# Node features in two halves: the second layer's first product as one 512-column matmul per tile in place of two of 256

## The edit

The lower half of the second features is written right behind the higher one (column 256 in place of 258 of a tile's row), and one matmul of 512 moving columns takes both, which fills a PSUM bank with two separate sums. ScalarE's instruction stays as it is: it reads the sum of the higher halves. VectorE's one instruction per strip becomes two: the first scales the first sum and takes off what ScalarE wrote, into a float32 work tile, the second scales the second sum and adds the work tile.

```diff
@@ tensor_program
-                    for part in range(2):
-                        ins = e.matmul(ps[:, bank, 0:D], counts[:, a, :], feat[:, a, part * LOW:part * LOW + D],
-                                       start=a == 0 and part == 0, stop=a == NT - 1 and part == 1)
+                    ins = e.matmul(ps[:, bank, 0:2 * D], counts[:, a, :], feat[:, a, 0:2 * D], start=a == 0, stop=a == NT - 1)
                 ins.then_inc(s_p1, 1)
@@ vector_program
             for s in range(NS):
-                vector_rest(e, s, NS + s, 6 + s % 2)
+                vector_both_rest(e, s, v, settle)
@@
+        def vector_both_rest(e, s, v, settle):
+
+            sums, inv = ps[0:SROWS, 6 + s % 2, :], binv[0:SROWS, s:s + 1]
+            e.wait_ge(s_high, NS + s + 1)
+            if s >= 2:
+                e.wait_ge(s_rest, NS + s - 1)
+            e.scalar_tensor_tensor(out=work[0:SROWS, s % 2, :], in0=sums[:, 0:D], scalar=inv, in1=ef[0:SROWS, s, 0:D],
+                                   op0=ALU.mult, op1=ALU.subtract).then_inc(vstep, v.one())
+            settle()
+            e.scalar_tensor_tensor(out=ef[0:SROWS, s, LOW:LOW + D], in0=sums[:, D:2 * D], scalar=inv, in1=work[0:SROWS, s % 2, :],
+                                   op0=ALU.mult, op1=ALU.add).then_inc(s_rest, 1)
@@ vector_first_layer
-            e.tensor_tensor(feat[:, a, LOW:LOW + D], work[:, 1, :], feat[:, a, 0:D], ALU.subtract).then_inc(s_feat2, 1)
+            e.tensor_tensor(feat[:, a, D:2 * D], work[:, 1, :], feat[:, a, 0:D], ALU.subtract).then_inc(s_feat2, 1)
```

## The computation

```python
def _hypergraph_conv(x, hei, W, b, num_nodes, num_edges):
    src = hei[0]
    he = hei[1]
    xw = x @ W.T
    ...
    edge_feat = b_inv[:, None] * jax.ops.segment_sum(xw[src], he, num_segments=num_edges)
    out = d_inv[:, None] * jax.ops.segment_sum(edge_feat[he], src, num_segments=num_nodes)
    return out + b
out = _hypergraph_conv(x, hyper_edge_index, W1, b1, N_NODES, N_HYPEREDGES)
out = _prelu(out, prelu_a)
out = _hypergraph_conv(out, hyper_edge_index, W2, b2, N_NODES, N_HYPEREDGES)
```

## Where the time went without the edit

| | before |
| --- | --- |
| time, median of 3 runs | 1094.64 us (1093.5 to 1095.98) |
| profiled execution: time, span | 1094.05 us, 1092.2 us |
| PE busy, mean granted clock | 960.2 us (88%), 0.937 |
| DVE, ACT busy | 637.7 us, 394.9 us |
| L936, the matmuls of the change | 1250 of 128x256, 140.1 us busy |
| stretch of L936 | 482.6 to 622.7 us from the span's start |

### Its profile

The page is one execution under the profiler, slowest core; times in us unless marked ns, Lnnn a source line. Parts: engine busy times, 40 slices in busy tenths (PEclk is TensorE's granted clock), DMA queues, the critical chain, the costliest instruction groups (busy, mean ns, idle before and its releaser), DMA issues. The chain is left out here.

```text
span 1092.2 us, 21993 instructions
## 1 busy us (share of the span) xinstructions
PE 960.2 (88%) x8293; PEld 757.7 (69%) x8293; DVE 637.7 (58%) x1705; ACT 394.9 (36%) x705; POOL 250.1 (23%) x296
## 2 busy tenths in 40 slices
PE   4788999999997999999999999999982599999930
PEld 1667898898896888878888755555661377777720
DVE  8776778778870565460000014567678577776736
ACT  6576778877761011110000013223332133333310
POOL 2200000000000111110000002445556466565510
PEclk9799999999998999999999999999885799999975
DMA  8643655654446778664444635455533122222256
GB/s 277 202 168 140 224 206 210 231 211 187 174 179 222 252 256 274 232 257 149 149 151 151 214 121 197 150 164 189 177 122 113 47 83 84 80 84 84 76 164 212
DMA packets 95894, 187.46 MB, mean 172 GB/s; under 512 B 6946, under 2 KB 70946, under 8 KB 95530
## 3 DMA queue, kind: packets, MB, share of 16 engines
q1 hardware_dynamic: 73850, 125.37, 32.6%
q0 software_dynamic: 18272, 56.14, 15.4%
q10 hardware_dynamic: 3664, 4.47, 1.3%
HBM read 109.07 MB, written 76.88 MB: 170 GB/s over the span
## 5 line engine op out<-in xcount | busy, mean ns | idle before, releaser
L973 PE MATMUL ps<-region 128*128 128x257 f16 x1250 | 165.2, 273 | 0.0
L999 PE MATMUL ps<-ef,blocks 125*128 125x257 f16 x1250 | 140.7, 274 | 7.4 <-DMA blocks<-counts_dst_side 7.4
L1018 PE MATMUL ps<-blocks,ef 125*128 125x512 f16 (+2 forms) x700 | 142.5, 365 | 1.1 <-DVE ef L1407 1.1
L936 PE MATMUL ps<-region 128*128 128x256 f16 x1250 | 140.1, 274 | 2.0 <-issue 2.0
L999 PEld LDWEIGHTS ps<-ef,blocks 125*128 125x128 f16 x1250 | 122.5, 98 | 25.6 <-issue 7.6
L936 PEld LDWEIGHTS ps<-region 128*128 128x128 f16 x1250 | 122.8, 98 | 19.3 <-issue 2.2
L973 PEld LDWEIGHTS ps<-region 128*128 128x128 f16 x1250 | 115.1, 98 | 12.1
L678 ACT ACTIVATE region<-ps 128x500 f16<-128x500 f32 (+1 forms) x175 | 95.6, 546 | 63.0 <-PE ps L907 61.2
L1018 PEld LDWEIGHTS ps<-blocks,ef 125*128 125x128 f16 x700 | 69.6, 101 | 68.8 <-issue 4.3
L1237 DVE TENSOR_TENSOR blocks<-edge_cols,iota_h 128x1024 f16<-128x1024 f16 (+1 forms) x175 | 109.3, 625 | 0.0
L907 PE MATMUL ps<-blocks 128*128 128x125 f16 x1250 | 101.4, 220 | 8.8 <-DVE blocks L1237 6.5
(11 more groups left out here) (251 smaller groups left out, 1236.3 us busy)
## 6 DMA issues: line engine op xcount, KB each, us to landing
ounts_src_side_then_rows<-region SPq DMA_DIRECT2D x25, 800.0 KB, 4.5
counts_dst_side<-region SPq DMA_DIRECT2D x25, 800.0 KB, 3.3
region<-ounts_src_side_then_rows SPq DMA_DIRECT2D x25, 800.0 KB, 4.5
blocks<-counts_dst_side SPq DMA_DIRECT2D x10, 1664.0 KB, 9.9
stage<-L_ffn_W POOLq DMA_DIRECT2D x32, 512.0 KB, 5.5
blocks<-counts_dst_side SPq DMA_DIRECT2D x10, 1536.0 KB, 6.7
weights_split<-region POOLq DMA_DIRECT2D x16, 512.0 KB, 6.1
region<-weights_split POOLq DMA_DIRECT2D x16, 512.0 KB, 5.8
```

What stands on the lines that cost most here:

```text
L936: ins = e.matmul(ps[:, bank, 0:D], counts[:, a, :], feat[:, a, part * LOW:part * LOW + D], start=a == 0 and part == 0, stop=a == NT - 1 an ...
L973: ins = e.matmul(ps[:, 4 + s % 2, 0:n], counts[:, a, :], feat[:, a, at:at + n], start=a == 0 and at == 0, stop=a == NT - 1 and at == LOW, ...
L999: ins = e.matmul(ps[:, node_bank(b0 + k), 0:n], blocks[0:SROWS, h % 3, s - s0, k * P:(k + 1) * P], ef[0:SROWS, s, at:at + n], start=s == 0 ...
L1018: ins = e.matmul(ps[:, 2 * (n % 2) + fb, 0:w], ef[0:SROWS, s, part * LOW + fb * P:part * LOW + (fb + 1) * P], blocks[0:SROWS, h % 3, s - s ...
```

## On the chip

About level: a run takes 0.27% less time than it did.

The changed kernel takes 1091.25 us (median of 11 runs, 1089.02 to 1093.14), the kernel before beside it 1094.26 us (11 runs, 1092.84 to 1096.29). The ratio is 0.9973 with a 95% interval of 0.9965 to 0.9982: 3.0 us faster, between 2.0 and 3.8.

A forecast was written before the change was run, and what follows sets the result against it. The prediction took TensorE to bound the kernel here. Matmuls save 3.3 us, less 0.5 us of longer wait after the last strip, net 2.8 us: 1092.0 us predicted, range 1089.8 to 1094.2.

The forecast's parts named there:

- TensorE (PE) bounds the stage: In the stage TensorE never waits, while ACT and DVE idle some 5 us of every strip until its sums are ready.
- VectorE's (DVE's) second reading is hidden: For 24 strips DVE's two dependent steps fit into the 5.4 us for which the other bank is being filled.
- The saving: In the stage's matmuls, 216 ns wide against 221 ns a pair: 5 ns times 625 pairs, 3.3 us.
- The reason given for the saving: In the stage's matmuls, columns are unchanged, so the 3.3 us saved is what a matmul costs beyond them.
- The last strip pays for DVE's second step: After the last strip, another reading of about 0.48 us and 0.04 us between: PE stands 1.6 us, not 1.08.
- The clock was the doubt: Behind the last strip's 1.6 us wait, a possible fall to half speed costing 1.7 us, the time about 1093.5 us.

## Looking back

### Why the prediction was right, and which term was off

The forecast was 1092.0 us, 2.6 us under the 1094.64 us of the kernel before; measured were 1091.25 us, 3.0 us under the 1094.26 us of the kernel before beside it. That the numbers lie so close is in part luck: the sum behind the forecast, 3.3 us saved less 0.5 us of wait, came to 2.8 us, but the stage of the trace gives 2.7 less 0.5, 2.2 us.

**The main cause.** The product runs 0.110 us faster a strip, 5.421 us in place of 5.531, because one matmul of 512 columns costs 4.4 ns less than two of 256 on the same weights (216.9 and 221.3 ns). In a kernel with the two DVE steps and the features side by side, but the matmul put back to a pair, the strips took 5.531 us again and the whole 1.0007 of the kernel before (0.9997 to 1.0017). Over 25 strips that is 2.7 us.

**TensorE (PE) bounds the stage, and VectorE's (DVE's) second reading is hidden: right.** ScalarE (ACT) and DVE stand idle for 4.4 to 5.1 us of each strip, before and after, so DVE's extra 12 us of work cost nothing in 24 of 25 strips.

**The saving was put at 3.3 us; it was 2.7.** This is the term that was off. The forecast took the 216 ns of a 512-column matmul from the next product and set it against 221 ns for a pair here, 5.2 ns before rounding. Here a wide matmul takes 216.9 ns on average: the tiles' moving rows lie 1028 bytes apart, and in the trace two tiles of every four take 215 ns and two 218 to 220. In the changed kernel with its tiles 1088 bytes apart all take 215.8.

The reason given for the saving, that it is what a matmul costs beside its columns, holds for only part of it. With the tiles 1088 bytes apart a pair takes 218.3 ns, so there one matmul less is worth 2.5 ns of the 4.4 saved, 1.6 us of the 2.7. The other 1.9 ns are a penalty that a pair pays more of (3.0 ns a tile at 1028 bytes) than a wide matmul does (1.1 ns). Only the runs at 1088 bytes tell the two shares apart, and not sharply: the fastest tiles at 1028 bytes show 1.7 to 2.2 ns between a pair and a wide matmul. The Trainium skill, page "TensorE: Matmul & The Clock Gate", section "Wait — 56ns, not 53.3ns?", states a fixed cost of about 2.5 ns a matmul at the full clock beside its columns, and 215.7 ns for 512 columns. The traces agree at 1088 bytes, with 2.5 and 215.8 ns; at 1028 bytes single tiles lie on both sides of that.

While the granted clock was 0.50, this case's wide matmuls stood 426 to 427 ns apart and those of the pairs 213 to 214, so the wide form saved nothing there. The Trainium skill, page "TensorE: Matmul & The Clock Gate", in the same section, states that at the half clock a matmul takes its columns alone, 426.7 ns for 512. The traces agree.

**The last strip pays for DVE's second step, 0.5 us: right.** The second product needs all strips' rests, so TensorE's wait ahead of it was put at 1.6 us in place of 1.08; it was 1.61 in the trace.

**The clock was the doubt; it held.** The forecast left open whether the longer wait would let TensorE's clock fall to half. After the 1.61 us the granted clock stayed at 1.00, and so it did with a wait of 1.60 or 1.61 us there in the three other kernels with two DVE steps: pairs of matmuls, wide ones with the tiles 1088 bytes apart, and pairs at 1088 bytes. How near the fall was is shown by one more DVE step: with 2.13 us the clock went to half in the profiled execution and cost 1.69 us. In that trace a third dependent step uses up the stage's whole gain: 139.51 us to the next product's first matmul and 1.69 us lost behind it are 141.20, where the kernel before has 141.21. Timed, that kernel still took 0.9982 of the one before (0.9971 to 0.9994), 2.0 us less, so the trace's loss isn't borne out in full.

**What stays open.** The stage accounts for 2.2 us net and the timed runs show 3.0 with an interval from 2.0 to 3.8. Whether the 0.8 us are noise or come from elsewhere isn't settled; the traces show shifts of 2 to 3 us between executions ahead of the stage, in code that is the same. Whether the 2.5 ns belong to the matmul or to the weight load that goes with each is open as well: in every run one went with the other.

### What to carry to other kernels

When two products use the same weights, one matmul of 512 columns in place of two of 256 can save a few ns a pair (4.4 here) even where the weight loads overlap the matmuls. Count against it what the engine that reads the sums has to do more: here that engine had 4.4 us or more of slack a strip, and the dependent step added at the stage's end cost 0.53 us once. Take the rate of the new form from rows with the same layout: here another stage's rate oversized the gain by a fifth. Look at the starts of single matmuls for a pattern that repeats with the tiles; spacing the tiles 1088 bytes apart in place of 1028 took it away and was worth 0.075 us a strip (5.456 in place of 5.531) to the narrow pairs, about two thirds of what the wide matmul brought, without any extra work for VectorE.

### What the runs showed of the hardware

**The offset of the moving rows costs time.** With float16 rows 1028 bytes from tile to tile, the time of a tile repeats every four tiles, where the offset comes back to the same remainder of 16 bytes: 215.0, 215.0, 219.7, 218.4 ns for wide matmuls, 216.7, 222.1, 223.4, 223.8 for pairs whose halves lie 512 bytes apart. At 1088 bytes every tile takes the same, 215.8 and 218.3 ns, which is not the lowest value of either pattern. Which remainders cost how much, and what else about the address counts, wasn't tried.

**The same wait did and did not let the clock fall.** Ahead of the stage PE waited 1.96 us in the kernel before and 1.96 us in the changed kernel with its tiles 1088 bytes apart. Windows of 2 us (the granted clock is the third number from the end), first the kernel before:

```profile
482.00:484.00 2.00, 1.42 (x7) 1.02 (x8) 1.86 (x5) 0.26 (x1) 0.56 (x1) 0.64 0.44 182
484.00:486.00 2.00, 2.00 (x12) 1.38 (x10) 1.30 (x2) 0.00 (x0) 0.40 (x1) 0.50 0.20 80
486.00:488.00 2.00, 2.00 (x20) 1.77 (x19) 0.00 (x0) 0.00 (x0) 0.15 (x1) 1.00 0.62 260
```

then the changed kernel at 1088 bytes:

```profile
480.00:482.00 2.00, 1.41 (x7) 0.71 (x8) 1.86 (x5) 0.27 (x1) 0.56 (x1) 1.00 0.42 178
482.00:484.00 2.00, 2.00 (x11) 0.88 (x9) 1.32 (x2) 0.00 (x0) 0.39 (x1) 1.00 0.20 84
484.00:486.00 2.00, 2.00 (x11) 0.90 (x10) 0.00 (x0) 0.00 (x0) 0.17 (x1) 1.00 0.62 260
```

From the stage's first matmul to ACT's first reading it is 7.42 us in the first (482.58 to 490.00) and 5.65 us in the second (480.59 to 486.24); 0.14 us of the difference are the strip's own (5.531 and 5.393 us), the rest is the clock. At the two ends of this stage, in the six kernels' traces, waits of 2.00, 2.13, 2.46, 2.50 and 2.75 us were all followed by half clock, those of 1.08, 1.60 and 1.61 us never. So a wait of about 2 us is where 1.7 us may be lost or not; whether that makes part of the spread between executions of one kernel isn't shown, as each was profiled once.

The length of one wait is not all that counts. In the kernel before the clock also fell at 677 us (granted 1.00 from 660 to 677 us, 0.52 from 677 to 680), where no single wait was over 0.36 us; there were four in 3.2 us, 1.1 us together.
